# Graph layer on one core: bias additions and two sums of the edge weights' stage placed later, one more row of counts copied, TensorE fillers added

**Profile.** The page is one execution under the profiler, slowest core; times in us unless marked ns, Lnnn a source line. Parts: engine busy times, 40 slices in busy tenths (PEclk is TensorE's granted clock), DMA queues, the critical chain, the costliest instruction groups (busy, mean ns, idle before and its releaser), DMA issues.

```text
span 816.3 us, 15043 instructions
## 1 busy us (share of the span) xinstructions
PE 785.8 (96%) x5422; PEld 473.8 (58%) x5422; DVE 689.5 (84%) x1234; ACT 642.7 (79%) x1152; POOL 133.7 (16%) x233
## 2 busy tenths in 40 slices
PE   2999998799999999999999999999999999999997
PEld 1444475645555666666666666666666666666664
DVE  6999876987778888888888888888888888888876
ACT  3888758586878888888888888888888888888750
POOL 3777572000001000000000010101010101010100
PEclk9999999899999999999999999999999999999999
DMA  8999950045647375656565666666665656563432
GB/s 340 408 408 409 420 229 2 2 154 163 175 127 209 97 186 131 183 133 178 135 176 146 164 152 159 155 155 156 155 158 152 159 152 161 149 164 96 93 63 104
DMA packets 37897, 142.08 MB, mean 174 GB/s; under 512 B 3896, under 2 KB 4288, under 8 KB 36800
## 3 DMA queue, kind: packets, MB, share of 16 engines
q1 hardware_dynamic: 29040, 109.66, 37.0%
q0 software_dynamic: 8640, 31.46, 22.8%
q10 hardware_dynamic: 144, 0.00, 0.0%
HBM read 76.09 MB, written 65.02 MB: 173 GB/s over the span
## 4 chain that ended last, share of the span: by engine, by line
PE 85%; DMA 4%; ACT 4%; DVE 4%; issue 2%; SPq 1%; POOL 0%; ACTq 0%; DVEq 0%; POOLq 0%
PE ps L1873 51%; PE ps L1906 8%; PE ps L1706 8%; PE ps L1940 7%; PE ps L1846 3%; PE ps L1847 3%; PE ps L1848 3%; DMA x<-in_x_dram 3%; DMA x_most<-in_x_dram 1%; DVE right L1186 1%; SPq L528 1%; ACT h L754 1%; ACT x L773 0%; ACT adj_t L870 0%; SPq L530 0%
## 5 line engine op out<-in xcount | busy, mean ns | idle before, releaser
L1873 PE MATMUL ps<-right,left 128*128 128x512 f16 x2004 | 452.7, 379 | 1.4 <-ACT u L864 0.7
L1873 PEld LDWEIGHTS ps<-right,left 128*128 128x128 f16 x2004 | 194.9, 98 | 212.9 <-ACT u L864 1.2
L942 ACT ACTIVATE z<-ps,dinv_y 128x128 f32<-128x128 f32 x472 | 128.1, 383 | 43.4 <-PE ps L1848 43.4
L815 ACT CAST left<-z 128x512 f16<-128x512 f32 x189 | 112.0, 626 | 24.5 <-DVE z L1282 13.2
L1306 DVE TENSOR_TENSOR left<-z,left 128x512 f16<-128x512 f32 x189 | 125.8, 683 | 1.0 <-ACT left L815 1.0
L1846 PE MATMUL ps<-w_hi,h_hi 128*128 128x128 f16 x496 | 87.0, 220 | 0.0
L1847 PE MATMUL ps<-w_lo,h_hi 128*128 128x128 f16 x496 | 87.0, 220 | 0.0
L1848 PE MATMUL ps<-w_hi,h_lo 128*128 128x128 f16 x496 | 86.9, 220 | 0.0
L1706 PE MATMUL ps<-x_most,ident 128*128 128x512 f32 x166 | 74.4, 609 | 11.6 <-ACT x_most L715 11.6
L754 ACT ACTIVATE h<-x,norms 128x1024 f32<-128x1024 f32 x62 | 77.2, 1246 | 6.2 <-DMA x<-in_x_dram 3.0
L1270 DVE TENSOR_TENSOR h_lo<-h,h_hi 128x1024 f16<-128x1024 f32 x60 | 73.2, 1220 | 9.3 <-ACT h_hi L761 9.3
(11 more groups left out here) (224 smaller groups left out, 1112.7 us busy)
## 6 DMA issues: line engine op xcount, KB each, us to landing
x<-in_x_dram SPq DMA_DIRECT2D x64, 512.0 KB, 5.2
out_dram<-x SPq DMA_DIRECT2D x61, 512.0 KB, 4.6
out_dram<-result POOLq DMA_DIRECT2D x60, 512.0 KB, 6.6
x_most<-in_x_dram SPq DMA_DIRECT2D x27, 1024.0 KB, 18.8
x_most<-in_L_gnn_gumbel_dram SPq DMA_DIRECT2D x8, 1024.0 KB, 21.5
x_end<-in_x_dram SPq DMA_DIRECT2D x4, 1024.0 KB, 19.7
out_dram<-result SPq DMA_DIRECT2D x2, 512.0 KB, 2.6
x_most<-in_x_dram SPq DMA_DIRECT2D x2, 256.0 KB, 2.9
```

The lines of the kernel that those rows point to most:

```text
L815: act.copy(left[:, left_slot(p, k), k, 0], z[:, place_in_z(p, of)]).then_inc(left_hi_ready, 1)
L942: mul = act.activation(z[:, of, c % KS * P:c % KS * P + P], y_bank(b)[:, c * P:c * P + P], ACT.Copy, scale=dinv_y[:, c:c + 1])
L1873: mm = pe.matmul(bank(BANK[k]), left[:, left_slot(p, k), k, left_part, i * P:i * P + P], right[:, right_half, i, RIGHT[k]], start=(k in OP ...
```

**Timings so far.**

- time, median of 3 runs: 819.4 us (818.74 to 819.54)
- the profiled execution's own time: 818.28 us
- its span: 816.3 us
- TensorE matmul busy: 785.8 us (96%)
- VectorE busy: 689.5 us (84%)
- ScalarE busy: 642.7 us (79%)
- TensorE's share of the chain that ended last: 85%
- mean granted TensorE clock: 0.996

**Task.**

```python
h = jnp.maximum(_layernorm(x, axis=-1), 0.0)
...
nmask = jnp.clip(adj_sym + jnp.eye(n, dtype=xp.dtype), 0.0, 1.0)
common = nmask @ nmask.T
max_common = common.max()
valid = adj_sym * (common > 1.0).astype(xp.dtype) > 0
struct = jnp.where(valid, common / max_common * common, 0.0)
W = adj * struct
deg = W.sum(axis=0)
dinv = jnp.where(deg > 0, deg ** (-0.5), 0.0)
Wn = dinv[:, None] * W * dinv[None, :]
xw = jnp.einsum('nbt,to->nbo', xp, weight)
out = jnp.einsum('sd,sbt->dbt', Wn, xw) + bias
return jnp.transpose(out, (1, 2, 0))    # added to x
```

**Change tried.**

- ScalarE's three bias additions leave their place ahead of the counts: the first goes behind the last rounding of weights, the other two behind the square root of the degrees.
- VectorE's sums of parts are each taken later: T4 of pair 1 one chunk later, T1 of pair 2 one chunk later, T3 of pair 2 behind the last split, T3 of pair 3 behind `dinv`.
- The counts of the last chunk too are copied to SBUF by ScalarE, and VectorE multiplies from the copy and no longer from PSUM.
- TensorE gets fillers: 12, 4, 20, 16 and 14 ahead of the transposes of chunks 3 to 7, 12 between the column sums of the two parts of the last three chunks, and 20 where there were 14 behind the column sums of chunks 5 and 6; behind the last column sums there are 6 where there were 8.

```diff
-            act.wait_ge(bias_in, 16)
-            for b in range(3):
-                add_bias(b)
             keep_counts(0)
             square_edges(0)
             for s in range(1, S):
-                if s < S - 1:
-                    keep_counts(s)
+                keep_counts(s)
                 round_weights(s - 1)
                 square_edges(s)
             round_weights(S - 1)
+            act.wait_ge(bias_in, 16)
+            add_bias(0)
             act.wait_ge(col_v_ready, 1)
             act.activation(col_sqrt[:], col_v[:], ACT.Sqrt).then_inc(col_sqrt_ready, 1)
+            add_bias(1)
+            add_bias(2)
...
-                if s < S - 1:
-                    dve.wait_ge(counts_ready, s + 1)
-                    dve.tensor_tensor(edges[:, s % 2], counts[:, s], adj[:, s], ALU.mult).then_inc(edges_ready, 1)
-                else:
-                    dve.wait_ge(common_done, s + 1)
-                    dve.tensor_tensor(edges[:, s % 2], ps[:, s % 2], adj[:, s], ALU.mult).then_inc(edges_ready, 1)
+                dve.wait_ge(counts_ready, s + 1)
+                dve.tensor_tensor(edges[:, s % 2], counts[:, s], adj[:, s], ALU.mult).then_inc(edges_ready, 1)
...
             between = {1: ((0, T1),), 2: ((0, T3), (0, T2)), 3: ((0, T4), (1, T1)), 4: ((1, T3),),
-                       5: ((1, T2), (1, T4)), 6: ((2, T1),), 7: ((2, T3),)}
+                       5: ((1, T2),), 6: ((1, T4),), 7: ((2, T1),)}
...
             parts(S - 1, 0)
             parts(S - 1, 1)
-            sum_parts(LAST, T3)
+            sum_parts(LAST - 1, T3)
             dve.wait_ge(degree_done, 1)
...
             dve.scalar_tensor_tensor(out=dinv[:], in0=inv_norm[:], scalar=Y_SCALE, in1=has_edge[:], op0=ALU.mult,
                                      op1=ALU.mult).then_inc(dinv_ready, 1)
+            sum_parts(LAST, T3)
             dve.wait_ge(live_turned, 1)
...
                 for part in range(2):
+                    if part and s >= S - 3:
+                        keep_busy(12)
                     pe.wait_ge(parts_ready, parts_done(s) - 1 + part)
...
+            FILL = (0, 0, 0, 12, 4, 20, 16, 14)
...
                 if s >= 5:
                     project(2, 0, range(2 * s - 10, 2 * s - 8))
+                if s >= 3:
+                    keep_busy(FILL[s])
                 turn_counts(s)
                 if s >= 3:
                     sum_columns(s - 3)
...
                 if s < S - 1:
-                    keep_busy(14)
-            keep_busy(8)
+                    keep_busy(20)
+            keep_busy(6)
             pe.wait_ge(edges_ready, S)
             pe.wait_ge(col_v_ready, 1)
```

**Effect.** About level: a run takes 0.36% less time than it did.

| | before | after |
|---|---|---|
| time, median of 7 runs each, same chip | 819.54 us (818.74 to 820.71) | 817.02 us (816.25 to 817.25) |
| ratio, 95% interval | | 0.9964 [0.9953, 0.9976] |
| span of the profiled execution | 816.3 us | 815.1 us |
| the profiled execution's own time | 818.28 us | 817.05 us |

The kernel is faster, by 2.5 us by the medians and by 2.0 to 3.9 us by the interval. The forecast was 1.6 us, 817.8 us against the measured 817.02.

A forecast was written before the change was run, and what follows sets the result against it. It took VectorE and ScalarE to bound the weights' stage, with TensorE carrying 85% of the chain. Gains of 1.35 and 0.2 us start the first product about 1.6 us earlier, kept to the end: 817.8 us, within 817.0 to 819.3.

The forecast's parts named there:

- 1.35 us up to the degrees: Weights' stage up to the degrees: the forecast's sum has the first product 1.35 us earlier from this part.
- 0.2 behind them: From the degrees to the first product: the forecast's sum has a further 0.2 us gained here.
- the bias additions cost 1.2 us, of which 0.65 is kept: Start of the weights: bias additions hold the first counts copy; TensorE binds next at the second chunk, keeping 0.65 of 1.2 us.
- booked at its pitch of 0.61 us: VectorE ahead of the last edges: one sum less stands there, worth 0.61 us from issue to issue.
- ends 1.45 us earlier: Last split of the weights: ends 1.45 us earlier through bias additions, one sum less and faster last edges, less a give-back.
- 0.3 us was taken off for ScalarE's extra copy: Last chunk's counts: the extra copy brings ScalarE's round close to the limit, so some 0.3 us is given back.
- the degrees come 1.3 to 1.4 us earlier: Degrees behind the last split: 1.3 to 1.4 us earlier, as new fillers leave TensorE late for the split by 0.15.
- the full clock gives 1.1 us behind the degrees: From degrees to products: with the clock kept full, TensorE's way is shorter by a further 1.1 us.
- the moved sum takes it down to 0.2: VectorE behind dinv: the moved sum fills its 0.81 us wait and takes nearly all the clock would give; 0.2 us stays.
- The strongest way to a slower end: Weights' end: clock falls all the same, TensorE ends column sums 3 us later, about 821.5 us; chance of any slower result 0.09.

**Why the forecast had the right direction and too small a size.**

**The main cause.** VectorE's and ScalarE's work ahead of the degrees became shorter, and TensorE's clock stayed full, so that the first product starts earlier. The change makes the way from the end of TensorE's last wait for the masks (`nmask`), where the edge weights begin, to the first product 2.16 us shorter in the trace (36.08 to 33.92 us), and the 651.5 us behind it stay as they are. Two things act together. In the traces the new order with the old fillers shortens that way by 0.87 us, the new fillers in the old order by 0.56 us, and both together by 2.16, 0.73 us more than the two added. Each part of the order, put back alone into the changed kernel, costs: the bias additions 0.63 us, the places of the sums 0.61 us, the last chunk's copy of counts 0.44 us. Their single timed executions, 817.52, 817.84 and 817.43 us, are all above the slowest of the changed kernel's seven, 817.25 us. Taking the fillers alone out of it costs 1.29 us in the trace, and less in most executions (below).

The forecast counted 1.35 us up to the degrees and 0.2 behind them; the traces show 1.79 and 0.37. Of the 0.61 us that it missed, 0.26 lie ahead of the last split, 0.18 between the split and the degrees, and 0.17 behind the degrees.

**That the bias additions cost 1.2 us, of which 0.65 is kept, was right in what is kept and too high in the cost.** The first copy of counts started 2.05 us behind the masks and starts 1.08 us behind them now, 0.97 us earlier and not 1.2. With the additions put back alone the last split came 0.62 us later and the first product 0.63. TensorE's second block of counts binds next, as forecast: in the changed kernel the second copy of counts waits 0.20 us for it.

**That the last split (of the eighth chunk's weights into their second f16 part) ends 1.45 us earlier was too small.** It starts 1.71 us earlier, 27.00 us behind the masks where it was 28.71. The sum taken out from in front of it was booked at its pitch of 0.61 us, but putting the sums back cost 0.73 us there: T4 stood right behind T2, another sum, that it reads, and such a pair is 0.72 us apart where others are 0.60 or 0.61. And 0.3 us was taken off for ScalarE's extra copy, which was not lost: multiplying from PSUM put back alone cost 0.49 us at the last split, nearly the whole difference between a multiplication of 1.22 us from PSUM and one of 0.69 from the copy. The three parts put back one by one add up to 1.84 us at the last split (0.62, 0.73 and 0.49), 0.13 us more than the 1.71 of all together; where they overlap was not looked for.

The difference between 1.22 and 0.69 us is one that the Trainium skill states ("VectorE: DVE Perf Modes", section "The perf-mode tier table (the rule you actually need)"): a tensor_tensor has a mode of twice the rate for two-byte operands in SBUF and only the plain one where they are fp32 or one lies in PSUM. The trace agrees, with 0.69 us against 1.22 for 1024 elements per partition. The copy changes both, from fp32 in PSUM to f16 in SBUF, and no run here separates the two.

**That the degrees come 1.3 to 1.4 us earlier was wrong.** They came 1.79 us earlier (28.78 us behind the masks, before 30.57). The forecast took off 0.15 us because the new fillers make TensorE late with the last column sums. The size was about right: where TensorE waits for the split, as in the kernel before, these sums start 1.28 us behind the split's start, and now they start 1.40 us behind it, 0.12 us late. But it costs hardly anything. The degrees need both TensorE's column sums and a free VectorE, and in the kernel before they waited for VectorE's own last sum, which started 1.25 us behind the split's start and took another 0.61; TensorE was done 0.21 us ahead of them. The sum that stands there now reads nothing of that split and starts 1.13 us behind it, so VectorE is free 0.12 us sooner. Of this 0.08 us is kept: the degrees start 1.78 us behind the start of the split, before 1.86, and 1.74 in the trace with the last counts multiplied from PSUM, where TensorE is not late, so that the lateness costs some 0.04 us. With the new fillers in the old order it was 1.86 us, exactly as before.

**That the full clock gives 1.1 us behind the degrees, and the moved sum takes it down to 0.2, had the right mechanism and both sizes wrong.** From the degrees to the first product it takes 5.51 us before and 5.14 after, 0.37 us less. With the clock full and no sum in this chain it is 4.94 us, in the old order with the new fillers and in the changed kernel with the sums put back. So the clock gives 0.57 us and not 1.1: at full clock TensorE is no longer without gaps, and with the fillers alone it waits 0.32 us for the degrees. And the sum takes 0.20 us and not 0.9, far less than its own 0.69, as it starts 0.08 us behind `dinv` and fills what is left of VectorE's wait for TensorE.

**What the forecast did not see is how much the fillers protect the order's gain.** This is no term of its sum, which compared the old schedule with the new one at full clock, and it does not explain the miss. It says what each half of the change is worth. In the old schedule the fillers are worth 0.56 us in the traces. With the new order and the old fillers the clock still falls, at about 155 us, and comes back at about 162, as long behind the masks as before. The degrees then come 1.8 us earlier, and their chain on TensorE lies almost whole in the slow stretch: 6.48 us instead of 5.51. So 0.97 us of the 1.84 us that the order gains up to the degrees is given back in that execution. With the fillers the granted clock is 1.00 throughout the weights and nothing is. That execution was among the slowest of its kernel, 818.42 us with the eleven timed between 816.91 and 818.43. By the medians of the timed runs the fillers are worth 0.29 us in the old order (819.24 to 818.95) and 0.67 us in the new one (817.69 to 817.02, in two separate rounds): the same direction, about half the size, and the 0.29 us is not clear of the noise. The cost of the clock is seen in the pitch of the 128-column matmuls, 0.11 us at a clock of 0.50 and 0.056 at 1.00. The Trainium skill ("TensorE: Matmul & The Clock Gate", the section "Wait — 56ns, not 53.3ns?") gives 106.7 and 55.6 ns from start to start for 128 columns at 1.2 and 2.4 GHz; the trace agrees.

**The strongest way to a slower end, that the clock falls all the same, did not occur:** the granted clock was 1.00 in every window of the weights. Its price of 821.5 us does not follow from the 3 us that it names: 819.4 us less the forecast's own 1.35 for the degrees and plus 3 us is about 821.05 us.

**The rest.** The timed difference is 2.5 us by the medians, the trace's is 2.16, which the interval of 2.0 to 3.9 us holds. That the two profiled executions differ by 1.23 us only (818.28 and 817.05) comes from their starts: the kernel before reached the masks 0.94 us sooner in its trace, and with 818.28 us it is below all seven of its timed runs. Part of what remains may be the clock. The mean granted clock of the kernel before in its 21 runs beside the experiments was 0.996 in 14 (median 819.07 us) and 0.990 to 0.994 in 7 (median 819.77, up to 820.19 us, though the fastest of all, 818.62, is one of them); in the changed kernel's seven runs it was 0.999 or 1.000. How much of the remainder that makes up was not isolated.

**What to carry to other kernels.**

When a chain across engines is shortened, price a low clock against the new schedule: the slow stretch can stay where it was while the work moves into it, and matmuls that only fill TensorE's gaps can be worth more with a reordering than without it (1.29 against 0.56 us here by one trace each, 0.67 against 0.29 us by the medians of the timed runs). A trace of one execution can lie at the edge of its kernel's runs, so its own time is to be read beside theirs. A reordering is priced by what holds each event in the old trace: here the degrees were held by VectorE's own sum and not by TensorE, so a faster clock alone brought them no earlier, and TensorE could be 0.12 us late at a cost of some 0.04 us. For an operation moved behind another one, look at the pitch to its new and its old neighbour and not only at its duration.

**What the runs showed of the hardware.**

- VectorE starts an operation of 1024 f16 elements 0.60 to 0.61 us behind another of 0.69 us when it reads nothing that the other wrote, and 0.72 us behind it when it does; behind a split of 1.22 us it is 1.13 and 1.25 us. The difference of 0.12 us is the same in both. An operation that reads what the one in front wrote also waits for its signal here, so the runs do not separate the two.
- The clock fell although TensorE was not idle for long at a time: the longest gap that the trace of the kernel before shows from 145 to 154 us is 0.78 us. There TensorE was busy 3.56 us of the 5 from 150 us on, and the clock was 0.50 from about 154 to 161 us; in the changed kernel it was busy all 5 and the clock stayed at 1.00. With the new order and the old fillers it was busy 3.44 of them, and the clock fell at about 155 us.
- A fall can come elsewhere too: in the trace of the old order with the new fillers the clock was 0.94 from 105 to 110 us and 0.71 from 110 to 115, ahead of all that was changed and with TensorE busy all of both stretches and of the 5 us before them, and its masks were the latest of all, at 130.23 us; in the kernel before it was 1.00 there. Whether the one made the other was not tested.
